# A decoder layer's cross-attention loop with keys spread by DMA, values copied in pairs, and layer norms in parts

### What does this kernel compute?

```python
x = layernorm(x + attn(x, ...))                 # 16 heads, latent keys and values
x = layernorm(x + xattn(x, ctx, Wq, Wkv, Wout)) # below
x = layernorm(x + ffn(x, ...))                  # shared experts + top 2 of 16

def xattn(q, latent_kv, Wq, Wkv, Wout):         # 16 heads of 32
    qp = q @ Wq.T
    k, v = split(latent_kv @ Wkv.T, 2)
    scores = einsum('bhqd,bhkd->bhqk', heads(qp), heads(k)) / sqrt(32)
    attn = softmax(where(causal, scores, min))
    return merge(einsum('bhqk,bhkd->bhqd', attn, heads(v))) @ Wout.T
```

### What does the change do?

- K: ACT and DVE write one whole copy each of a half's keys (all 128 partitions, kx); four DMAs, one a head, spread both parts into a doubled kb that DVE has set to zero.
- Z: every second batch, two batches are copied together to a float32 buffer zf, heads 0 and 1 by ACT and heads 2 and 3 by DVE; POOL makes hi (times one) and lo of zf.
- POOL also makes both parts of the weights of K and V; the attention loop's last group has lists of its own, in which K and V of the first half come before the layer norm; kb, x1T and others lie elsewhere in memory.
- The loop's steps begin with S; the lists of cross-attention are new, with one of its own for its last group, that also holds the first four feed-forward units (FF).
- Layer norm 1 is done in three parts, layer norm 2 in two; rows 2 and 3 of seven are scaled by DVE, the others by ACT (Identity with scale and bias); a one-element activation asks for Sqrt, or Exp, ahead of need.
- The first feed-forward weights have a buffer of their own and are split by POOL. The 30 zero stores are now copies from DRAM and stand in the attention loop, and the constants of the routing are loaded by SP after the last cross-attention weights.

```diff
-LN_PARTS = [(0, TT - 2), (TT - 2, TT)]
+LN_PARTS = [[(0, 4), (4, 6), (6, TT)], [(0, 4), (4, TT)]]
+ROWS_ON_DVE = [2, 3]
...
-_pe = [("Z", 3), ("S", 0), "fill", ("T", 1)]
-_act = [("Z", 3), "fill", ("S", 0), ("T", 1)]
-_dve = [("S", 0), ("Z", 3), "fill", ("N", 0), ("T", 1)]
+X_PE = weave(range(4, 12), [("S", 0), "fill", ("Z", 3), ("T", 1), "late"], wrap=True, fill={
+    5: [(NEXT, "K", 0)], 6: [(NEXT, "Q", 0)], 7: [(NEXT, "V", 0)], 8: [(NEXT, "K", 1), ("W", 1)],
+    9: [("W", 2), (NEXT, "Q", 1)], 10: [("W", 3), ("W", 4)], 11: [(NEXT, "V", 1)]},
+    late={7: [("W", 0)], 11: [("W", 5), ("W", 6)]})
+X_ACT = weave(range(4, 12), [("S", 0), "fill", ("Z", 3), ("T", 1), "late"], wrap=True, fill={
...
+X_DVE = weave(range(4, 12), [("Z", 4), ("N", 1), ("S", 0), "early", ("T", 2), "fill"], wrap=True, fill={
...
+X_POOL = weave(range(4, 12), ["early", ("N", 0), ("Z", 3), "fill"], wrap=True, fill={
+    4: [(NEXT, "L")], 5: [("X",)]}, early={4: [(NEXT, "LK")]})
...
 SP
+                for i in range(NZERO):
+                    sp.dma_start(rows_in[i, g - 1, :, :], d["zeros"]).then_inc(zero_st, 16)
...
+            def spread_keys(g, half):
+                sp.wait_ge(x_free["K"], XJ.count(("K", half), g))
+                for h in range(GH):
+                    r = slice(DXH * h, DXH * (h + 1))
+                    sp.dma_start(f32(kb[r, half, :, :, h, :]).rearrange("p a b s -> p (a b) s"),
+                                 f32(kx[r, half, :, :]).rearrange("p a (b s) -> p (a b) s", b=HB))\
+                      .then_inc(kb_ld[half], 16)
...
 POOL
+            def split_z(g, j):
+                first = j if alone(g, j) else j - 1
+                done = B * g + j + 1
+                pool.wait_ge(z_hi, NG * B + done)
+                pool.wait_ge(z_free, 2 + NG * B + done)
+                src = zf[:, j // 2 % 2, first % 2:j % 2 + 1, :]
+                cols = slice(first * S, (j + 1) * S)
+                hi, lo = (x[:, cols].rearrange("p (b s) -> p b s", s=S) for x in (zx_hi, zx_lo))
+                high(hi, src).then_inc(zs_hi, j + 1 - first)
+                pool.wait_ge(zs_hi, done)
+                low(lo, src, hi).then_inc(zs_lo, j + 1 - first)
...
 ACT
-                        for h in range(GH):
-                            r = slice(DXH * h, DXH * (h + 1))
-                            ins = copy(kb_hi[r, HB * j:HB * j + HB, h, :],
-                                       bank[r, 0:HALF].rearrange("p (b s) -> p b s", b=HB))
+                        act.wait_ge(kb_ld[j], 16 + 64 * g)
+                        ins = copy(kx[:, j, 0, :], bank[:, 0:HALF])
...
-                    for h in range(GH):
-                        r = slice(DXH * h, DXH * (h + 1))
-                        ins = copy(zx_hi[r, j * S:(j + 1) * S], ps[r, 4 + j % 2, h * S:(h + 1) * S])
-                    ins.then_inc(z_hi, 1)
+                    for h, dst, src in heads_apart(j, not alone(g, j)):
+                        if h < 2:
+                            ins = copy(dst, src)
+                    ins.then_inc(z_hi, 1 if alone(g, j) else 2)
...
+            def row(i, t):
+                nc.scalar.activation(acc[:, t, :], acc[:, t, :], ACT.Identity, bias=minus[:, t:t + 1],
+                                     scale=rstd[:, t:t + 1]).then_inc(ln_row, 1)
+            def function_ready(func):
+                nc.scalar.activation(warm[:, :], one[:, :], func)
...
 DVE
-                        for h in range(GH):
-                            r = slice(DXH * h, DXH * (h + 1))
-                            ins = low(kb_lo[r, bs, h, :],
-                                      bank[r, 0:HALF].rearrange("p (b s) -> p b s", b=HB),
-                                      kb_hi[r, bs, h, :])
+                        ins = low(kx[:, j, 1, :], bank[:, 0:HALF], kx[:, j, 0, :])
...
-                        ins = low(zx_lo[r, cols], ps[r, 4 + j % 2, h * S:(h + 1) * S], zx_hi[r, cols])
+                        if h >= 2:
+                            ins = nc.vector.tensor_copy(dst, src)
```

More of the change, by code:

```diff
@@ L113, in group_of, with ln_part @@
     return (1, item[1:]) if item[0] == NEXT else (0, item)
-LN_PARTS = [(0, TT - 2), (TT - 2, TT)]
-TURN_BANK = [(0, 1, 2, 3, 0, 1, 2), (0, 1, 2, 3, 4, 3, 7)]
+LN_PARTS = [[(0, 4), (4, 6), (6, TT)], [(0, 4), (4, TT)]]
+TURN_BANK = [(0, 1, 2, 3, 4, 5, 3), (0, 1, 2, 3, 4, 5, 3)]
+def ln_part(i, r):
+    return sum(len(parts) for parts in LN_PARTS[:i]) + r
+LN_ALL = ln_part(len(LN_PARTS), 0)
+ROWS_ON_DVE = [2, 3]
+ROWS_ON_ACT = [t for t in range(TT) if t not in ROWS_ON_DVE]
 ATT_PRE = [("E", 0), ("O", 0), ("A", 0), ("R", 0), ("E", 1), ("A", 1), ("A", 2), ("O", 1), ("Q", 0, 0),
            ("R", 1), ("Q", 1, 0), ("Q", 2, 0), ("Q", 3, 0), ("Q", 0, 1), ("G", 0), ("SB", 0), ("Q", 1, 1)]
+_start = {
+    0: [("SB", 1), ("G", 1), ("Q", 2, 1), ("SB", 2), ("G", 2), ("B", 0), ("B", 1)],
+    1: [("B", 2), ("Q", 3, 1)]}
 _fill = {
-    0: [("SB", 1), ("G", 1), ("Q", 2, 1), ("SB", 2), ("G", 2), ("B", 0), ("B", 1)],
-    1: [("B", 2), ("Q", 3, 1)],
+    **_start,
     2: [("G", 3), (NEXT, "SA", 0), ("G", 4)],
@@ L162 @@
-_pe = [("Z", 3), ("S", 0), "fill", ("T", 1)]
-_act = [("Z", 3), "fill", ("S", 0), ("T", 1)]
-_dve = [("S", 0), ("Z", 3), "fill", ("N", 0), ("T", 1)]
[L165 to L168, removed]
+    8: [(NEXT, "Q", 1, 0), ("W", 4), (NEXT, "Q", 2, 0), (NEXT, "Q", 3, 0), (NEXT, "Q", 0, 1)],
@@ new lines @@
+    9: [(NEXT, "G", 0), ("W", 5), (NEXT, "SB", 0), (NEXT, "Q", 1, 1), ("W", 6)]}
+_pe, _act = [("Z", 2), ("S", 0), ("T", 1), "fill"], [("Z", 2), ("T", 1), ("S", 0), "fill"]
+_dve, _pool = [("S", 0), ("T", 1), ("Z", 2), ("N", 0), "fill"], [("N", 0), "fill"]
+ATT_PE, ATT_ACT, ATT_DVE = (weave(range(10), p, fill=_fill) for p in (_pe, _act, _dve))
+ATT_POOL_PRE = [("O", 0), ("R", 0), ("O", 1), ("R", 1)]
+ATT_POOL = weave(range(10), _pool, fill={3: [(NEXT, "O", 0)], 4: [(NEXT, "R", 0)], 6: [(NEXT, "O", 1)],
+                                         7: [(NEXT, "R", 1)]})
@@ L171, with __init__ @@
+X_LAST_ACT = [
[4 rows of a table added]
+X_LAST_DVE = [
[6 rows of a table added]
+X_LAST_POOL = [("N", 4), ("Z", 1), ("X",), ("N", 5), ("N", 6), ("Z", 3), ("N", 7), ("Z", 4), ("Z", 5), ("Z", 6),
+               ("Z", 7)]
 class Jobs:
-    def __init__(self, first, pre, body, kinds):
+    def __init__(self, first, pre, body, last, kinds, done=()):
         self.pre = [i for i in pre if i[0] in kinds]
         self.body = [i for i in body if group_of(i)[1][0] in kinds]
-        self.last = [i for i in self.body if i[0] != NEXT]
-        own = self.pre + self.last
+        self.last = [i for i in last if i[0] in kinds]
+        own = list(done) + self.pre + [i for i in self.body if i[0] != NEXT]
@@ L180, in __init__ @@
         self.per = {k: sum(i[0] == k for i in own) for k in kinds}
+        own += [i for i in self.last if i not in own]
         self.rank = {i: sum(j[0] == i[0] for j in own[:n]) for n, i in enumerate(own)}
@@ L225, in turns @@
     with fori(0, NG - 1) as g:
-        run([i for i in body if i[0] != LAST], jobs.body, g, jobs.base(g))
-    run([i for i in body if i[0] != NEXT], jobs.last, NG - 1, jobs.base(NG - 1))
+        run(body, jobs.body, g, jobs.base(g))
+    run(last, jobs.last, NG - 1, jobs.base(NG - 1))
 def last_batch(tile):
@@ L249, in build @@
         ident = sb("ident", [P, P])
+        one = sb("one", [P, 1])
+        warm = sb("warm", [P, 1])
+        minus = sb("minus", [P, TT])
         stats = sb("stats", [P, TT, 6])
@@ L300, in build, with gap @@
         xat = ExitStack()
[L301 to L303 removed]
+        def gap(name, upto):
+            sb(name, [P, upto - sum(held)], at=xat)
+            held.append(upto - sum(held))
+        held = [3 * B * S + 2 * X_SIZE + 2 * B * P + KD * T + 2 * T]
         cx = sb("cx", [P, B, S], at=xat)
@@ L362, in build @@
         w_ld = [sem(f"w_ld{k}") for k in range(KD)]
+        one_set, fw0_hi, fw0_lo = map(sem, "one_set fw0_hi fw0_lo".split())
+        kb_ld = [sem(f"kb_ld{half}") for half in range(2)]
         pack_ld = [sem(f"pack_ld{half}") for half in range(2)]
@@ L459, in _ @@
+            spread_keys(0, 0)
+            sp.wait_ge(a_free["W"], 1 + NG * TT)
+            for s in range(2):
+                sp.dma_start(w1f[:, s, :], d["wf"][s, :, :]).then_inc(f_ld[s], 16)
+            sp.wait_ge(kb_zero, 4)
+            spread_keys(0, 1)
             with sp.Fori(1, NG) as g:
                 sp.wait_ge(xl_lo, g)
-                sp.dma_start(stage[:, 0:X_O], d["wx"][g, :, 0:X_O]).then_inc(st_ld, 16)
+                load_x(g, 0, X_O, xl_ld)
                 sp.wait_ge(xo_lo, g)
-                sp.dma_start(stage[:, X_O:X_SIZE], d["wx"][g, :, X_O:X_SIZE]).then_inc(xo_ld, 16)
@@ L465, in _ @@
-                sp.wait_ge(zero_set, 1)
-                for i in range(NZERO):
-                    sp.dma_start(rows_in[i, g - 1, :, :], zero[:, :]).then_inc(zero_st, 16)
+                load_x(g, X_O, X_SIZE, xo_ld)
+                spread_keys(g, 0)
+                spread_keys(g, 1)
```

(185 more changed lines are left out.)

414 lines of the change are left out of this document (193 added, 221 removed), and 20 rows, old and new, of tables (ATT_LAST_ACT, ATT_LAST_DVE, X_LAST_ACT, X_LAST_DVE).

### What does the profiler show before the change?

One profiled execution on the slowest core, in us unless ns is written; L12 is line 12 of the kernel. 1 busy time (PEld: TensorE's weight loads), 2 busy tenths in 40 slices (PEclk: granted clock), 3 DMA queues, 4 the chain that ended last, 5 costly groups with the idle time before them and its releaser, 6 DMA issues.

```text
span 920.4 us, 13297 instructions
## 1 busy us (share of the span) xinstructions
PE 844.5 (92%) x4302; PEld 718.5 (78%) x4302; DVE 567.2 (62%) x1098; ACT 501.8 (55%) x1329; POOL 218.7 (24%) x231
## 2 busy tenths in 40 slices
PE   7978999999999986788887699999999999999997
PEld 5767888888788775577766487888888988889896
DVE  4654653753753668587987965635566665666467
ACT  5415744753753752688787552416374664837250
POOL 0212230230131134133232100160223222321330
PEclk9979999999999997999999799999999999999999
DMA  8022211311221001040330221173465464654432
GB/s 317 8 81 62 109 46 36 120 40 40 79 81 40 30 20 38 1 144 3 139 125 0 70 69 46 53 250 99 149 197 173 163 233 139 207 172 138 126 103 80
DMA packets 33678, 92.66 MB, mean 101 GB/s; under 512 B 6736, under 2 KB 12656, under 8 KB 32480
## 3 DMA queue, kind: packets, MB, share of 16 engines
q1 hardware_dynamic: 22352, 53.81, 18.2%
q0 software_dynamic: 11280, 38.25, 12.8%
HBM read 63.73 MB, written 20.97 MB: 92 GB/s over the span
## 4 chain that ended last, share of the span: by engine, by line
PE 64%; DVE 12%; issue 12%; ACT 8%; POOL 2%; SPq 1%; DMA 1%; ACTq 0%; POOLq 0%; DVEq 0%
PE ps L1309 51%; ACT Pt L675 3%; PE ps L1324 3%; PE ps L1641 2%; DVE kb_lo L865 2%; PE ps L1369 2%; ACT kb_hi L612 2%; PE ps L1631 1%; PE ps L1453 1%; DVE zx_lo L865 1%; DVE negmax L936 1%; SPq L435 1%; DVE acc L952 1%; POOL Pt L489 1%; ACT zx_hi L612 1%
## 5 line engine op out<-in xcount | busy, mean ns | idle before, releaser
L489 POOL TENSOR_TENSOR Pt<-Pt,rowinv 112x448 f32<-112x448 f32 x64 | 59.9, 935 | 271.1 <-DVE rowinv L943 270.7
L675 ACT ACTIVATE Pt<-ps,negmax 112x112 f32<-112x112 f32 x256 | 87.2, 357 | 21.6 <-DVE negmax L936 21.4
L1309 PE MATMUL ps<-x2T_hi,ws_hi 128*128 128x448 f32 x256 | 95.6, 373 | 0.6 <-DVE x2T_lo L865 0.6
L1309 PE MATMUL ps<-x2T_lo,ws_hi 128*128 128x448 f32 x256 | 94.2, 368 | 0.0
L1309 PE MATMUL ps<-x2T_hi,ws_lo 128*128 128x448 f32 x256 | 94.0, 367 | 0.0
L800 ACT ACTIVATE hf<-ps,b 128x448 f32<-128x448 f32 x64 | 40.6, 635 | 93.0 <-PE ps L1309 92.4
L1309 PE MATMUL ps<-w_hi,h_hi 128*128 128x512 f32 x224 | 89.0, 397 | 0.0
L1309 PE MATMUL ps<-w_hi,h_lo 128*128 128x512 f32 x224 | 87.9, 392 | 0.0
L1309 PE MATMUL ps<-w_lo,h_hi 128*128 128x512 f32 x224 | 87.6, 391 | 0.0
L865 DVE TENSOR_TENSOR h_lo<-hf,h_hi 128x448 fp32r<-128x448 f32 x64 | 39.9, 624 | 48.8 <-ACT h_hi L801 48.6
L1201 DVE TENSOR_TENSOR acc<-ps,acc 128x512 f32<-128x512 f32 x56 | 38.6, 690 | 42.6 <-PE ps L1309 41.8
(11 more groups left out here) (283 smaller groups left out, 2333.8 us busy)
## 6 DMA issues: line engine op xcount, KB each, us to landing
stage<-in_wf SPq DMA_DIRECT2D x32, 513.0 KB, 3.9
rows_in<-zero SPq DMA_DIRECT2D x30, 256.0 KB, 3.2
xs<-rows_in POOLq DMA_DIRECT2D x29, 256.0 KB, 4.3
rows_out<-yb POOLq DMA_DIRECT2D x29, 256.0 KB, 2.7
stage<-in_wa SPq DMA_DIRECT2D x4, 1408.0 KB, 6.1
stage<-in_wb SPq DMA_DIRECT2D x4, 1280.0 KB, 5.5
qr<-ro_hi SPq DMA_DIRECT2D x64, 56.0 KB, 1.9
qr<-ro_lo SPq DMA_DIRECT2D x64, 56.0 KB, 1.9
```

The costliest lines, as they stand in the source:

```text
L489: nc.gpsimd.tensor_tensor(p, p, rowinv[0:S, b % 2, :].unsqueeze(2).broadcast_to([S, GH, S]), ALU.mult).then_inc(norm_done, 1)
L675: last = nc.scalar.activation(Pt[0:S, b % 2, h * S:(h + 1) * S], ps[0:S, b % 2, h * S:(h + 1) * S], ACT.Exp, bias=negmax[0:S, b % 2, h:h + 1],
L1309: ins = mm(dst, w, x, start=start and i == 0, stop=stop and i == len(ops) - 1, skip_group_check=not (start and stop))
```

### How fast was the old version?

| | |
|---|---|
| time, median of 3 runs | 925.0 us (923.31 to 925.41) |
| the profiled execution | 922.51 us, span 920.4 us, mean granted clock 0.969 |
| PE busy | 844.5 us, 92% of the span |
| DVE busy | 567.2 us, 62% |
| ACT busy | 501.8 us, 55% |
| POOL busy | 218.7 us, 24% |
| chain that ended last | PE 64%, DVE 12%, issue 12%, ACT 8%, POOL 2% |

### What did the forecast say?

The prediction took PE, its work unchanged, to bound the cross-attention loop once DVE and ACT fell to some 20 us a group. Savings of 12 + 14 + 9 = 35 us led to 889 us predicted, range 874 to 904.

### Did it help?

New time over old: 0.9768, so faster.

The changed kernel takes 901.93 us (median of 4 runs, 900.73 to 902.72) against 925.2 us: ratio 0.9768, 95% interval 0.9749 to 0.9788. That is faster by 23.3 us, inside the forecast's range and 13 us short of its 36. In the three later series of runs the kernel before had medians of 922.9, 922.7 and 922.3 us, so some 2 of the 23.3 us may lie in its four runs here. The 19.5 us are divided at events that both kernels have. "Row maximum" is DVE's maximum over one batch's scores.

The account below looks back on a forecast made before the run.

Parts of the forecast that it names:

- The loop, forecast 12 us less: Cross-attention loop: each of three passes falls from about 36 to 32 us, 4 us less each, with PE as bound.
- The sizes of the copies: Loop group: value copies 5.8 us less on DVE, 5.3 on ACT; key copies 3.7 less on DVE, about as much on ACT.
- three equal loads of which two become smaller: Loop group: PE 30.9, ACT 29.7, DVE 28.7 us busy; ACT and DVE fall to some 20, PE stays unchanged.
- The stretch ahead of the loop, forecast 14 us less: Before cross-attention settles: split layer norm, early root and earlier first keys and values remove 14 of 19 us of PE idling.
- a reciprocal on DVE that waits for ACT's square root: First layer norm, ahead of the loop: its reciprocal, waiting for the square root, holds the chain for 6.68 us.
- Behind the loop, forecast 9 us less: After cross-attention: layer norm in parts with first feed-forward units among its turns saves 9 of 11 us.
- The strongest way to the slower side: Attention groups: zero fills ahead of weights on SP cost some 10 us in each of four, ending at 930 us; slower 0.06.
- The three terms: Savings in the loop, ahead of it and behind it: 12 + 14 + 9 = 35 us.

### Why was the prediction right, and where it fell short?

The time fell in the main because keys and attended values no longer leave PSUM in small pieces. The three loop passes of cross-attention came down from 109.5 to 97.9 us, 11.6 of the 19.5 us by which the two profiled executions differ, and with the new copies put into the old order of steps they still took 98.0 us. So the copies, together with the places given to the projections and the key and value weights split on POOL, carry the loop's gain, and opening the steps with the scores adds nothing that the runs show. The traces name the way for the keys: in the kernel before, the chain that ended last runs through their copies for 23% of the three passes (and through those of the attended values for 10%), and PE waits 6.1 us for their lo part. In the changed kernel it waits only 0.8 us, for the DMAs that spread them; with the keys copied head by head again, and the new places of the projections kept, 8.3 us. What the places are worth by themselves no run shows.

- **The loop, forecast 12 us less: 11.6.** The forecast left PE as the bound, with 31 us of unchanged work a pass and 1 us of waits: 32 us. A pass took 32.6 us, but PE was busy for only 29.4 of it and idle for 3.2. Two misses nearly cancelled, so the number is in part luck. In the kernel before PE was busy for 31.2 us a pass, with as many matmuls, at a mean granted clock of 0.91 to 0.95, in the changed one the clock is granted in full. The shorter busy time is 5.4 of the 11.6 us, and the forecast had no term for it. The sizes of the copies held: DVE and ACT fell from 29 to 22 us a pass (forecast 20), POOL rose to 16 and held PE up for little. The reason given, three equal loads of which two become smaller, was only half of it. Under the new lists a pass took 37.9 us with the keys copied head by head again, 40.1 with the values, 49.1 with both, while DVE and ACT were busy for only 25 to 31 us of it. With the values undone it is the ring that sets the loop, from row maximum (DVE's maximum over one batch's scores) to exponentials to ACT's copies to DVE's subtractions and back. The pairs also cut a link of the ring: DVE copies heads of its own from PSUM and no longer waits for ACT's part.
- **The stretch ahead of the loop, forecast 14 us less: 7.0** (3.3 up to the first row maximum of cross-attention, 3.7 up to that of batch 4). This is the step that failed. The forecast read 6.68 us on the chain as a reciprocal on DVE that waits for ACT's square root, which an early table load and a norm in parts would remove. It was the addition of epsilon, an instruction of five elements that lasts 0.17 us where POOL is idle, and it was held until two memsets of POOL had ended. Keeping POOL's memsets away from it in the kernel before, with one more wait and nothing else, took the instruction to 0.63 us, the first row maximum 5.9 us ahead and the time from 922.3 to 916.8 us. The change removed that hold-up without aiming at it, by zeroing the key buffer on DVE, but the four memsets of 1.55 us now stood on DVE's own path, and two instructions of POOL, the second a pass over the query weights, held the addition for 1.97 us again. So the first variances were ready at 352.1 us, against 350.4 before. With the memsets on POOL, clear of that instruction, and the query weights split a step earlier, the changed kernel took 894.5 us, and the stretch was 14.0 us shorter than in the kernel before: as much as was forecast, by another mechanism.
- **Another suspect in that stretch fell.** Splitting the first feed-forward weights on POOL stands between the first batches' normalisings and on the chain there; with it moved to the last group the kernel took 902.2 us and those batches as long as before (12.55 and 12.3 us).
- **Behind the loop, forecast 9 us less: 6.4** up to the first feed-forward product. The forecast counted idle time of PE, but only some 2.5 us of that went (from 11.2 to 8.6); 3.9 us are busy time of PE (from 21.1 to 17.2, 91 and 90 matmuls), at a granted clock of 1.00 instead of 0.79. In the 18.2 us ahead of that product DVE is busy for 16.1 and PE for 11.0, which points to DVE's sums, statistics, rows and subtractions as what is left. No run tried this.
- **The rest.** The strongest way to the slower side, zero fills ahead of the attention weights, did not come about: between the first row maximum of attention's first group and that of its last the kernels take 216.66 and 216.63 us. The three terms came to 25.0 us instead of the 35 that the forecast adds up to (its 889 us takes off 36), and 5.4 us were lost elsewhere, where it had no term: 1.3 us ahead of attention's first row maximum, and 4.1 behind the first feed-forward product. The latter is not a matter of single runs: from that product to the end the changed kernel and seven variants of it take 391.4 to 393.0 us, the kernel before 388.9 and, with POOL's memsets later, 387.4. There the 672 matmuls of 512 columns of the feed-forward part's second product last 395 to 401 ns on the mean instead of 391 to 397, which is 2.3 us; why they do is open.

### What carries over to other kernels?

When an instruction of a few elements lasts microseconds in a chain, look first at what the other engines do in exactly that time: its end tells what held it better than its place in the program. A memset is not free because its engine is idle; ask which small instruction of VectorE falls into it. And in a loop of several engines count the links of the ring, each a hand-over from one engine to another, before the sums of busy time.

### What did the runs show of the hardware?

A VectorE tensor_scalar from SBUF to SBUF of four or five elements a partition did not get in between GpSimd instructions that followed one another at once: it took 6.67 us across the end of a subtraction and two memsets, 5.25 us across four instructions (a product, a subtraction and two memsets), 1.97 us across two, 0.63 and 0.74 us behind the end of one, and 0.17 us with GpSimd idle. The Trainium skill, in SBUF — State Buffer, section "Who interferes with whom", states that such an instruction in a two-port mode and a GpSimd instruction exclude each other for the whole instruction. The traces agree, though they do not show the mode, and in them the loser waited for a whole row of instructions.

Copies out of PSUM on ScalarE took 253 ns for 32 x 112 elements and 346 ns for 32 x 224: doubling the width adds 93 ns. By that slope an estimated 160 ns, nearly two thirds of the small copy, do not depend on the width. The Trainium skill, in VectorE: DVE Perf Modes, section "The TRN2 errata", gives 172 cycles and one a column for such a copy at 1.2 GHz; the slope agrees (112 columns are 93 ns), and the sums, 237 and 330 ns, lie 16 ns below both measurements.

TensorE was granted its full 2.4 GHz in all three passes of the changed kernel; in those of the kernel before the mean was 0.91 to 0.95.
